# Grouped convolution behind a group norm on eight cores: the order of SyncE's loads and copies, the warm-up and the place of the statistics' matmuls

**Profiler page.** One profiled execution on the slowest core, in us unless ns is written; L12 is line 12 of the kernel. 1 busy time (PEld: TensorE's weight loads), 2 busy tenths in 40 slices (PEclk: granted clock), 3 DMA queues, 4 the chain that ended last, 5 costly groups with the idle time before them and its releaser, 6 DMA issues.

```text
span 228.5 us, 9684 instructions; the slowest of 8 cores (224.6 to 228.5 us)
## 1 busy us (share of the span) xinstructions
PE 205.6 (90%) x4124; PEld 164.7 (72%) x4124; DVE 177.6 (78%) x406; ACT 161.5 (71%) x254; POOL 139.7 (61%) x178
## 2 busy tenths in 40 slices
PE   0098889939999999999999999999999999999992
PEld 0054565626999878898689877796996899877880
DVE  3877799974789899979888969799898974645544
ACT  7353995996667888888978977878877888622230
POOL 9934789687824767768575849495757668530000
PEclk9999999997999999999999999999999999999999
DMA  6999789999997499999999999999999929496225
GB/s 154 262 300 335 262 202 348 366 391 368 330 327 263 161 332 270 402 284 400 339 378 310 396 314 367 332 334 367 323 389 348 367 100 361 159 340 251 89 96 191
DMA packets 30570, 68.02 MB, mean 298 GB/s; under 512 B 6976, under 2 KB 20416, under 8 KB 30528
## 3 DMA queue, kind: packets, MB, share of 16 engines
q1 hardware_dynamic: 23664, 54.34, 70.1%
q0 software_dynamic: 6720, 12.91, 16.0%
q10 hardware_dynamic: 144, 0.17, 0.2%
HBM read 19.05 MB, written 18.87 MB: 166 GB/s over the span
## 4 chain that ended last, share of the span: by engine, by line
PE 54%; DMA 22%; DVE 11%; SPq 7%; issue 2%; ACT 2%; POOL 1%; DVEq 0%; ACTq 0%
PE y_ps L727 37%; DMA images<-x 17%; PE out_ps L740 12%; DMA stacked<-split 5%; PE out_ps L767 4%; DVE piece_stats L526 3%; DVE images L620 2%; SPq L286 2%; DVE y_sb L613 2%; SPq L294 2%; SPq L308 1%; SPq L269 1%; ACT split L440 1%; DVE newton L558 1%; POOL split L381 1%
## 5 line engine op out<-in xcount | busy, mean ns | idle before, releaser
L727 PE MATMUL y_ps<-stacked,conv_w 128*32 128x480 f16 (+1 forms) x2880 | 176.6, 363 | 3.8 <-DMA stacked<-split 3.4
L727 PEld LDWEIGHTS y_ps<-stacked,conv_w 128*32 128x32 f16 x2880 | 124.8, 97 | 27.7 <-DMA stacked<-split 3.9
L381 POOL TENSOR_TENSOR split<-xn_piece,split 128x480 f16<-128x480 f32 (+1 forms) x75 | 76.8, 1035 | 51.7 <-ACT split L440 49.9
L456 ACT ACTIVATE y_sb<-y_ps,y_scale 128x480 f16<-128x480 f32 (+1 forms) x80 | 51.4, 643 | 44.6 <-PE y_ps L727 44.3
L740 PE MATMUL out_ps<-y_sb,mix_w 128*32 128x480 f16 (+1 forms) x960 | 80.4, 361 | 0.1
L613 DVE SCALAR_TENSOR_TENSOR y_sb<-y_ps,y_scale,y_sb 128x480 f16<-128x480 f32 (+1 forms) x80 | 54.8, 685 | 25.9 <-ACT y_sb L456 25.7
L440 ACT ACTIVATE split<-images,norm_bias,norm_scale 128x480 f16<-128x480 f32 (+1 forms) x80 | 60.2, 761 | 2.3 <-DVE norm_bias L568 2.3
L526 DVE BATCH_NORM_STATS2 piece_stats<-images 128x6 f32<-128x480 f32 (+1 forms) x80 | 49.3, 631 | 10.3 <-DMA images<-x 10.2
L434 ACT ACTIVATE xn_piece<-images,norm_bias,norm_scale 128x480 f32<-128x480 f32 (+1 forms) x71 | 54.0, 762 | 4.1 <-DVE norm_bias L568 3.9
L740 PEld LDWEIGHTS out_ps<-y_sb,mix_w 128*32 128x32 f16 x960 | 48.1, 97 | 7.9 <-DVE images L620 0.6
L620 DVE SCALAR_TENSOR_TENSOR images<-out_ps,images 128x480 f32<-128x480 f32 (+1 forms) x80 | 50.0, 628 | 0.0
(11 more groups left out here) (40 smaller groups left out, 48.1 us busy)
## 6 DMA issues: line engine op xcount, KB each, us to landing
stacked<-split SPq DMA_DIRECT2D x42, 299.8 KB, 5.0
stacked<-split POOLq DMA_DIRECT2D x84, 149.9 KB, 5.5
out<-images SPq DMA_DIRECT2D x49, 240.0 KB, 6.3
images<-x SPq DMA_DIRECT2D x48, 240.0 KB, 7.1
images<-x SPq DMA_DIRECT2D x16, 432.0 KB, 6.5
out<-images SPq DMA_DIRECT2D x15, 432.0 KB, 7.7
stacked<-split SPq DMA_DIRECT2D x6, 375.0 KB, 3.3
stacked<-split SPq DMA_DIRECT2D x6, 224.5 KB, 4.8
```

What stands on the lines that cost most here:

```text
L381: nc.gpsimd.tensor_tensor(rows(split[:, m % NR, 1, :], at, ROWS[c]), xn(t).rearrange("p (r w) -> p r w", w=HW), rows(split[:, m % NR, 0, : ...
L456: nc.scalar.activation(y_sb[:, t % YS, 0, 0:n], y_ps[:, t % YR, 0:n], ACT.Identity, scale=y_scale[:, 0:1]).then_inc(y_hi_made, 1)
L727: mm = nc.tensor.matmul(y_ps[WIDE * j:WIDE * (j + 1), t % YR, 0:ROWS[c] * HW], conv_w16[:, j, k, :], rows(stacked[:, m % ER, j, :], BASE + ...
```

**Starting point.**

- median of 3 runs: 229.81 us (228.79 to 231.53)
- profiled execution: 230.32 us, span of its slowest core 228.5 us
- spans of the 8 cores: 224.6 to 228.5 us, granted clock 0.986 to 1.000
- TensorE busy: 205.6 us (90%)
- VectorE, ScalarE, GpSimd busy: 177.6, 161.5, 139.7 us (78, 71, 61%)
- DMA: 68.02 MB, mean 298 GB/s
- chain that ended last: PE 54%, DMA 22%, DVE 11%, SyncE's queue 7%

**Computes.**

```python
def _gn(v, G=32, eps=1e-5):           # v: (128, 128, 48, 48)
    g = v.reshape(B_, G, C_ // G, H_, W_)
    m = mean(g, axis=(2, 3, 4)); s = var(g, axis=(2, 3, 4))
    return ((g - m) / sqrt(s + eps)).reshape(v.shape)

# 128 channels: 32 of the centre, 24 of each of four directions
yc  = dwconv(xc, 3x3)                 # depthwise
yh, yv, yd1, yd2 = dwconv(xh, row of 5), dwconv(xv, column of 5), dwconv(xd1, diagonal of 5), dwconv(xd2, other diagonal of 5)
out_cen  = cen2cen @ yc + par2cen @ (yh + yv) + dia2cen @ (yd1 + yd2)
out_dirs = [cen2dir @ yc + dir2dir @ t for t in (yh, yv, yd1, yd2)]
x = x + concatenate([out_cen] + out_dirs)   # of the normalised x, added to x
```

**Change tried.** Six things change. SyncE waits for the third piece of image 0 before it issues the loads of images 1 and 2. Its order at the start is another: the stacked copies of image 0 stand ahead of the loads of image 3, and the loads of image 4 ahead of the copies of image 1; in the steps that follow, two quarters of image 5 and all of image 6 and 7 come later, so that the copies of image 2 (step 5) stand ahead of them. ScalarE scales the mix weights after image 0's high halves, and VectorE makes their maximum after image 0's aggregate. The warm-up has 24, 3 and 4 matmuls around `means(1)` and `variances(1)`. In the steady part, `means` of an image goes from the middle of a convolution to its end (for image 3 the other way), `variances` of image 3 to the end. The scale and bias of image 2 go from ahead of step 0 to step 1.

```diff
-MEASURED = [15, 15, 15, 18, 20, 22, 24, 25, 26, 27, 28, 29]
+MEASURED = [15, 17, 17, 19, 20, 22, 24, 25, 26, 27, 28, 29]
-EARLY_LOADS = {5: [0, 0, 0, 0], 6: [4, 4, 6, 7], 7: [9, 10, 11, 12]}
+EARLY_LOADS = {5: [0, 0, 5, 5], 6: [6, 7, 8, 9], 7: [10, 11, 12, 13]}
-LATE_MEANS = (3, 4, 5)
-WARM_UP = 28
+SLIPPED = (3,)
+WARM_UP = (24, 3, 4)
...
+            sp.wait_ge(first_loaded[2], 16)
             for m in (1, 2):
                 for q in range(len(QUARTERS)):
                     load(m, q)
-            for q in range(2):
+            for copy in range(COPIES):
+                stack_first(0, copy, 0)
+            for q in (0, 1):
                 load(3, q)
             for copy in range(COPIES):
-                stack_first(0, copy, 0)
-            load(3, 2)
-            for copy in range(COPIES):
                 stack_first(0, copy, 1)
-            load(3, 3)
-            for copy in range(COPIES):
-                stack_first(1, copy, 0)
+            for q in (2, 3):
+                load(3, q)
             for q in range(len(QUARTERS)):
                 load(4, q)
-            for copy in range(COPIES):
-                stack_first(1, copy, 1)
+            for h in range(2):
+                for copy in range(COPIES):
+                    stack_first(1, copy, h)
...
-            act.wait_ge(y_scale_made, 1)
-            nc.scalar.activation(mix_rows, mix_rows, ACT.Identity, scale=mix_inv[:, 0:1]).then_inc(mix_scaled, 1)
-            act.wait_ge(mix_scaled, 1)
-            nc.scalar.activation(mix_w16[:, 0, :], mix_rows, ACT.Identity).then_inc(mix_scaled, 1)
             deviation(0)
             place_free(0)
             for t in range(NCH):
                 high_part(t)
                 if t in SCALAR_XN:
                     normalised_chunk(t).then_inc(second_xn_made, 1)
+            act.wait_ge(y_scale_made, 1)
+            nc.scalar.activation(mix_rows, mix_rows, ACT.Identity, scale=mix_inv[:, 0:1]).then_inc(mix_scaled, 1)
+            act.wait_ge(mix_scaled, 1)
+            nc.scalar.activation(mix_w16[:, 0, :], mix_rows, ACT.Identity).then_inc(mix_scaled, 1)
...
-            def mix_scales():
+            def mix_largest():
                 link(nc.vector.tensor_reduce(mix_max[:, :], mix_rows, AX.X, ALU.max, apply_absolute_value=True))
                 link(nc.vector.tensor_scalar(mix_max[:, :], mix_max[:, :], 1e-30, None, ALU.max))
+
+            def mix_scales():
                 link(nc.vector.reciprocal(mix_inv[:, :], mix_max[:, :]))
...
                     part_taps()
-                    mix_scales()
             channel_stats(0)
+            mix_largest()
             channel_gap(0)
             channel_spread(0)
+            mix_scales()
             scale_and_bias(0)
...
             y_lo(0)
-            scale_and_bias(2)
...
                 if t > 0:
                     y_lo(t)
+                if t == 1:
+                    scale_and_bias(2)
                 chain(t, 3)
...
                 for k in range(PASSES):
                     if k == PASSES // 2:
-                        statistics(t)
+                        middle_statistics(t)
...
-            def late_means(t):
-                for m in LATE_MEANS:
-                    if t == CHAIN_STEP[m] + 1:
+            def middle_statistics(t):
+                for m in range(2, B):
+                    if m in SLIPPED and t == CHAIN_STEP[m] + 2:
                         means(m)
-
-            def statistics(t):
-
+                    if m not in SLIPPED and t == (2 if m == 2 else CHAIN_STEP[m] + 2):
+                        variances(m)
+
+            def late_statistics(t):
                 for m in range(2, B):
-                    if m not in LATE_MEANS and t == (1 if m == 2 else CHAIN_STEP[m] + 1):
+                    if m not in SLIPPED and t == (1 if m == 2 else CHAIN_STEP[m] + 1):
                         means(m)
-                    if t == (2 if m == 2 else CHAIN_STEP[m] + 2):
+                    if m in SLIPPED and t == CHAIN_STEP[m] + 2:
                         variances(m)
...
-            warm_up()
+            warm_up(WARM_UP[0])
             means(1)
+            warm_up(WARM_UP[1])
             variances(1)
+            warm_up(WARM_UP[2])
             pe.wait_ge(weights_made, TILES)
             for t in range(T):
                 conv(t)
-                late_means(t)
+                late_statistics(t)
```

More of the change, by code:

```diff
@@ L761, in variances, with warm_up @@
                 mm.then_inc(group_var_made, 1)
-            def warm_up():
+            def warm_up(n):
                 pe.wait_ge(stack_zeroed[ER - 1], ZEROED[ER - 1])
-                for k in range(WARM_UP):
+                for k in range(n):
                     nc.tensor.matmul(out_ps[0:96, 0, 0:TILES * 120], stacked[:, ER - 1, 0, 0:96],
                                      stacked[:, ER - 1, :, 0:120], start=True, stop=True)
-            def late_means(t):
-                for m in LATE_MEANS:
-                    if t == CHAIN_STEP[m] + 1:
+            def middle_statistics(t):
+                for m in range(2, B):
+                    if m in SLIPPED and t == CHAIN_STEP[m] + 2:
                         means(m)
-            def statistics(t):
+                    if m not in SLIPPED and t == (2 if m == 2 else CHAIN_STEP[m] + 2):
+                        variances(m)
+            def late_statistics(t):
                 for m in range(2, B):
-                    if m not in LATE_MEANS and t == (1 if m == 2 else CHAIN_STEP[m] + 1):
+                    if m not in SLIPPED and t == (1 if m == 2 else CHAIN_STEP[m] + 1):
                         means(m)
-                    if t == (2 if m == 2 else CHAIN_STEP[m] + 2):
+                    if m in SLIPPED and t == CHAIN_STEP[m] + 2:
                         variances(m)
```

**Outcome.** The edit cost 1.1% of the run time.

The changed kernel takes 232.44 us (median of 4 runs, 232.35 to 232.91) against 229.55 us of the kernel before (median of 4): the ratio is 1.011 with a 95% interval of 1.0066 to 1.0154. The prediction was 225.4 us, with a range up to 229.4. The profiled execution took 232.46 us; spans of its cores are 226.7 to 230.7 us, and the granted clock is 0.977 to 1.000.

What follows compares the result with a forecast made beforehand. The prediction took TensorE to bound the kernel from about 51 us to the last stores. Its terms, 2.7 + 1.0 + 0.3 and half of 0.8, summed to 4.4 us, giving 225.4 us, range 222.6 to 229.4.

Steps and rivals of the forecast that it cites:

- TensorE bounds the kernel from 51 us on: From about 51 us to the last stores: TensorE busy 49.00, 49.98 and 49.66 us of stretches of 49, 50 and 50.
- The wait ahead of image 2 goes: Before image 2's first convolution: copy's flight falls from 11.85 us to 7 to 8, saving 2.7 of TensorE's 3.4 us stall.
- The granted clock's dip behind the wait goes: At image 2's first convolution (2.96 us against 2.04) and mix (1.20 against 0.61): perhaps 1.0 us saved.
- Image 0 comes 0.8 us earlier: In image 0's statistics: VectorE's four mix-weight operations move behind the aggregate, about 0.8 us earlier; half counted in the sum.
- The statistics at the ends of convolutions give 0.3 us: In TensorE's stream: short waits go, which mostly only shortened the later stall; 0.3 us counted.
- The strongest way to slower: At the start: idle DMA, then collisions; first convolution 2 us later, image 2's stall stays, 231.8 us; over 1% slower: 0.07.

**Why the prediction was wrong.**

The main cause of the measured 1.1%: the new order puts image 4's loads ahead of image 1's stacked copies in SyncE's queue, at a time when the DMA engines are already behind, because the loads of image 3 were moved later too. TensorE then waits for image 1: its first convolution starts at 36.4 us (mean of the cores) instead of 34.8. With nothing but image 1's first three copies put back ahead of image 4's loads, it starts at 32.9 us, and the kernel takes 228.06 us, 0.9913 of the kernel before (0.9879 to 0.9948), where the changed kernel stands at 1.011.

The late image 1 reaches the end of the kernel by a detour. Image 2's first convolution starts at 50.1 us in both kernels. But the matmuls of image 3's statistics stand in image 1's first chunk (step 5 of the 80), so that image 3's bias comes at 43.3 us instead of 40.6. ScalarE, which makes image 3's high halves from it, is then busy without a gap worth the name (15.08 of 15.50 us on the slowest core), and some 17.7 us behind the bias VectorE has the spread of image 5 ready, for whose variances TensorE waits in step 13 (the fourth chunk of image 2): 2.1 to 2.2 us on all eight cores, where in the kernel before one core waited 1.4 us and no other more than 0.2. Image 3's first convolution starts at 65.8 us instead of 63.1.

Point by point:

- *TensorE bounds the kernel from 51 us on, so the change can only win or lose ahead of that.* The start decides, but not where the border was drawn: the whole net loss falls behind 51 us. The chunks of image 2 take 15.7 us instead of 13.0, with the wait in step 13. That TensorE was busy for all of that stretch before doesn't mean that it stays so when what feeds it comes later.
- *The wait ahead of image 2 goes, for 2.7 us, because image 2's copies stand ahead of loads.* This is the step that failed, twice over. The wait did go: TensorE's idle time just ahead of image 2's first convolution was 2.5 us in the mean of the cores and is now none. But that convolution starts at 50.1 us in both kernels: the last of image 1 ends 2.8 us later (49.7 instead of 46.9), since a new wait, of some 3 us, had come in at image 1. The prediction had itself noted that image 4's loads are issued earlier (it said 6 us; 4.8 were measured), and had entered it only as a help to image 2; it never asked which copies they now stand in front of. A copy of image 1 on the slowest core is in flight for 8.49 us from 28.87 us, behind 1,824 KB of loads (three quarters of 240 KB and one of 432 for image 4, one of 240 and one of 432 for image 3) instead of 432 KB. And it counted the gain at image 2 in full, without a look at what comes next: with image 1's copies put first image 2 starts 2.4 us earlier than before the change, but image 3 only 0.9, because there too TensorE waits 1.4 to 2.2 us in step 13.
- *The granted clock's dip behind the wait goes, for 1.0 us.* It went from image 2 (where four cores had it) and came with the new waits: at image 1 on five cores and behind the wait in step 13 on four. On one core the granted clock is 0.69 from 36 to 40 us, and 1.00 there with image 1's copies put first. That a dip goes with its wait was right, and for that reason it worked against the change.
- *Image 0 comes 0.8 us earlier, since the work on the mix weights leaves VectorE's path.* The size was right, the reason mostly wrong. The first aggregate ends at 10.44 us instead of 11.22 (mean of the cores), but at 10.97 without the hold (SyncE's wait ahead of the loads of images 1 and 2): the mix weights alone give 0.25, since VectorE then waits for image 0's last piece (1.05 us on one core), and the hold, in which the prediction saw only a danger, gives the other 0.5. The gain doesn't reach TensorE: the first convolution starts at 22.6 us instead of 22.0. Without the hold it starts at 21.8. The third of image 0's copies is issued 0.4 us earlier with the hold than without, but the first convolution comes 5.0 us behind it instead of 3.8; that the held loads are then still in the queue is the likely reason, as two more loads ahead of these copies made it 23.8 us.
- *The statistics at the ends of convolutions give 0.3 us.* Not shown in the time, either way. Put back in the changed kernel they change less than can be measured (1.008 beside 1.011), and in the kernel before with image 4's loads first, the new places move the ratio from 0.9952 to 0.9977, with intervals that overlap. In the traces both sides can be seen: in that second pair a wait of 0.9 us ahead of image 1 goes, and image 3's bias comes 0.9 us later, since its means now stand in the middle of step 5 and not ahead of it.
- *The strongest way to slower: the hold delays the first convolution by 2 us and image 2's wait stays, 231.8 us.* Its time is near the measured one by luck, its mechanism is not what happened: image 2's wait went, the hold costs 0.8 us at the first convolution, and without it the kernel takes 232.26 us, ratio 1.0082.

That it is bytes and not the time of SyncE's issues was shown by four tiny loads ahead of image 1's copies, with image 4's own loads behind them: the copies are issued from 26.05 us on one core, 1.5 us later than without them and only 0.7 us earlier than in the changed kernel, and image 1 starts at 32.7 us in the mean of the cores (228.65 us in all, 0.9934). The Trainium skill, page "DMA: Bandwidth & Descriptors", section on queues, rings and completion order, says that on each DMA engine the descriptors of one issuing engine's queue are consumed in ring order. The runs agree with that rule: what stands behind 1,824 KB waits for them.

And the order is bad only in company. In the kernel before, image 4's loads ahead of image 1's copies made it faster, 228.87 us, ratio 0.9952: there, image 3's first two loads were issued by 10 us, the copies landed for a start of image 1 at 35.3 us, only 0.5 later, and the early loads took 0.6 us off image 2's start. With image 3's loads late as well, the same kernel goes to 1.0062 and image 1 to 36.8 us. And in the changed kernel, image 3's first two loads put back early take it from 1.011 to 1.0029, and image 1 from 36.4 to 35.4 us. Image 3's late loads alone did no harm either: they are still there in the kernel with 0.9913. What is lost with them is DMA time early on. Over the seven kernels with image 4's loads ahead of image 1's copies, image 1 starts the later, the less had been moved by 24 us (mean of the cores): from 6.42 MB and 35.0 us over 6.17 and 35.4 (image 3's first loads put back early) and 5.97 and 36.4 (the changed kernel) to 5.85 and 36.8. How much of the 1.1% belongs to each of the two moves can't be said as a sum, since each changes what the other costs.

The Trainium skill, page "TensorE: Matmul & The Clock Gate", part 1, says that the array's clock has two states, 1.2 and 2.4 GHz, and that activity of the engine lifts it to the upper one. The trace agrees: behind a wait of 3.95 us the stretch shows 0.69, a mix of the two, and 1.00 where TensorE had no such wait.

**What to carry to other kernels.**

Whoever moves a load forward in a queue should write down what it now stands in front of, with the bytes, and when that is needed; a wait taken from one image is easily handed to the one before it. Judge the move by the start of each stage, not by the one wait that was to go: here the wait ahead of image 2 went from 2.5 us to none, and the stage behind it began at the same microsecond. Look also for the wait that comes next: the path over ScalarE let the start of image 3 gain only 0.9 of the 2.4 us that image 2 had gained in the best order. DMA time left unused early is paid for when the engines are full, so two moves that are harmless alone can cost together.

**What the runs showed of the hardware that I had not expected.**

The time that SyncE spends on issuing a load doesn't follow its bytes: four issues of 8 elements a partition took 1.9 to 3.0 us on the eight cores, four of 1,152 KB in all 2.4 to 3.6 us in the same kernel and 2.2 to 2.3 us in the kernel before. They put off the copies behind them by 1.5 us on one core and TensorE hardly at all, while the same place taken by 1,152 KB put image 1 off by 3.5 us (36.4 against 32.9).

Holding the loads of images 1 and 2 back until image 0's third piece had landed did bring image 0's last piece sooner, though that piece had been issued ahead of those loads: its aggregate ends at 10.4 us with the hold and at 11.0 without (means of the cores). Over all kernels with the new place of the mix weights it is 10.4 to 10.6 us in five with the hold, and 11.0 and 11.1 in two without. So loads behind a transfer in the same issuing queue can still delay its end; why, these traces don't settle.
